# A delta rule in blocks of four tokens: forward substitution, state in PSUM, sums and additions on TensorE

## The edit

The state is held in PSUM with the key channel on the partition and (batch, value channel) on the free dimension, one sequence of 256 positions in 64 blocks of four. Ahead of the loop, forward substitution over the keys within each block (pair products on DVE, summed over keys by TensorE with a matrix of ones per head) makes the four tokens of a block independent given the block's start state; GpSimd does the same substitution for the values. In the loop DVE multiplies the PSUM state by each of four keys, TensorE sums over keys (`head_sum`) onto the injected values, DVE multiplies the four errors by the write keys, and TensorE adds them to the state with an identity matrix. ScalarE copies the errors out, DMAs pick one value channel each into the output layout, and GpSimd adds the next value and multiplies the gate. The joining of the halves goes. The loops are unrolled in the program where they were hardware loops. In the diff, removed bodies of the old engines' programs are cut (they are shown above).

```diff
     SLOT = 8
-    HALF = SEQ // 2
-    SLOTS = HALF // SLOT
+    STEP = 4
+    PAIRED = STEP * (STEP - 1) // 2
+    BLOCKS = SEQ // STEP
+    QUARTERS = 4
+    RUN = BLOCKS // QUARTERS
+    CHUNK = 8
+    CHUNKS = BLOCKS // CHUNK
+    WIDE = BATCH * HD
     CH = TOK // 512
     with Phase(nc, "da") as ph:
-        betaT, gateT = (ph.sb(x, [P, TOK]) for x in ("betaT", "gateT"))
-        vT = ph.sb("vT", [P, TOK + SLOT])
-        S = ph.sb("S", [P, 3, HD, BATCH])
-        out = sh.XNT[:].rearrange("p (b t) -> p b t", b=BATCH)
+        betaT, vT = (ph.sb(x, [P, TOK + SLOT]) for x in ("betaT", "vT"))
+        gateT = ph.sb("gateT", [P, TOK])
         rT = ph.sb("rT", [P, TOK])
         woT = ph.sb("woT", [P, P])
-        spread = ph.sb("spread", [P, HD, P])
+        head_sum = ph.sb("head_sum", [P, P])
 
         with Phase(nc, "ds") as ps:
             raw = ps.sb("raw", [P, 2, P])
@@ -2144,14 +2148,13 @@
 
                 @block.gpsimd
                 def _(pool):
-                    nc.gpsimd.memset(spread[:], 0.0).then_inc(zeroed, 1)
+                    nc.gpsimd.memset(head_sum[:], 1.0).then_inc(zeroed, 1)
                     pool.wait_ge(zeroed, 1)
-                    for k in range(HD):
-
-                        nc.gpsimd.tensor_copy(
-                            spread[:, k, :].rearrange("p (h d) -> p h d", d=HD),
-                            sh.ident[:].rearrange("p (h d) -> p h d", d=HD)[:, :, k:k + 1].broadcast_to([P, HEADS, HD])
-                        ).then_inc(spread_ok, 1)
+                    for n, (step, base) in enumerate(((-HD, 0), (HD, HD - 1))):
+                        nc.gpsimd.affine_select(out=head_sum[:], in_=head_sum[:], compare_op=ALU.is_ge, fill=0.0, base=base,
+                                                pattern=[[step, HEADS], [0, HD]], channel_multiplier=1 if step < 0 else -1
+                                                ).then_inc(spread_ok, 1)
+                        pool.wait_ge(spread_ok, n + 1)
 
                 @block.tensor
                 def _(pe):
@@ -2215,8 +2218,8 @@
                     nc.vector.tensor_scalar(n2[:], n2[:], 1e-24, None, ALU.max).then_inc(sqrt_in, 1)
                     for n in range(2 * CH):
                         dve.wait_ge(th_ok, n + 1)
-                        dst = (betaT, gateT)[n // CH]
-                        nc.vector.tensor_scalar(dst[:, (n % CH) * 512:(n % CH + 1) * 512], th[:, n % 2, :], 0.5, 0.5,
+                        dst, sign = ((betaT, -0.5), (gateT, 0.5))[n // CH]
+                        nc.vector.tensor_scalar(dst[:, (n % CH) * 512:(n % CH + 1) * 512], th[:, n % 2, :], sign, sign,
                                                 ALU.mult, ALU.add).then_inc(half_ok, 1)
                     dve.wait_ge(sqrt_ok, 1)
                     nc.vector.reciprocal(inv[:], norm[:]).then_inc(chain, 1)
@@ -2227,180 +2230,214 @@
                                                 .broadcast_to([P, 4, HEADS, HD]), ALU.mult).then_inc(unit_ok, 1)
 
                     dve.wait_ge(half_ok, CH)
-                    b, r = (x[:].rearrange("p (b t) -> p b t", b=BATCH) for x in (betaT, rT))
-                    nc.vector.memset(b[:, :, 0:1], 0.0)
+                    starts = betaT[:, 0:TOK].rearrange("p (b t) -> p b t", b=BATCH)
+                    nc.vector.memset(starts[:, :, 0:1], 0.0).then_inc(half_ok, 1)
+                    nc.vector.memset(betaT[:, TOK:TOK + SLOT], 0.0).then_inc(half_ok, 1)
+                    dve.wait_ge(half_ok, 2 * CH + 2)
                     for c in range(CH):
                         dve.wait_ge(r_ok, c + 1)
-                        two = slice(2 * c, 2 * c + 2)
-                        nc.vector.tensor_tensor(b[:, two, 1:SEQ], b[:, two, 1:SEQ], r[:, two, 0:SEQ - 1], ALU.mult)
+                        nc.vector.tensor_tensor(betaT[:, 512 * c + 1:512 * c + 513], betaT[:, 512 * c + 1:512 * c + 513],
+                                                rT[:, 512 * c:512 * c + 512], ALU.mult)
 
...
-            RUNS = (slice(0, 1), slice(1, 3))
+            by_block = [t.rearrange("p (b n i) -> p b n i", b=BATCH, i=STEP) for t in (
+                rT[:], betaT[:, 1:TOK + 1], vT[:, 1:TOK + 1], sh.XN[:].rearrange("p t c -> p (t c)"))]
+            keys, writes, v_next, values = by_block
+            pair_rest = ps.sb("pair_rest", [P, 2 * RUN * BATCH * PAIRED])
+            pair_first = sh.XNT[:, 0:2 * RUN * BATCH * PAIRED]
+            pair_cols = RUN * BATCH * PAIRED
+            prod, away = ps.sb("prod", [P, STEP, WIDE]), ps.sb("away", [P, STEP, WIDE])
+            picked = ps.sb("picked", [P, HD])
+            vhat = ps.sb("vhat", [P, 4, STEP, BATCH, HD])
+            errs = ps.sb("errs", [P, 2, HD, BATCH, CHUNK * STEP])
+            out = sh.XNT[:].rearrange("p (c b t) -> p c b t", c=CHUNKS, b=BATCH)
+            part_k, part_v = (ps.sb(x, [P, BATCH, RUN, STEP - 1]) for x in ("part_k", "part_v"))
+            state = ps.bank("state")
+            err = ps.bank("err", (P, 2, 2, 512))
+            pair_ps = ps.bank("pair_ps", (P, 3, 512))
+            (ready, pairs_ok, pair_mm, pair_kept, k_ok, v_copied, v_ok, vhat_ok, v_mm, prod_ok, err_mm, away_ok, state_mm,
+             kept, whole) = (ps.sem(x) for x in (
+                 "ready", "pairs_ok", "pair_mm", "pair_kept", "k_ok", "v_copied", "v_ok", "vhat_ok", "v_mm", "prod_ok",
+                 "err_mm", "away_ok", "state_mm", "kept", "whole"))
+            moved = [ps.sem(f"moved{i}") for i in range(2)]
+
+            def pairs(q):
+
+                t, at = (pair_first, q) if q < 2 else (pair_rest[:], q - 2)
+                return t[:, at * pair_cols:(at + 1) * pair_cols]
+
+            FIRST = (0, 3, 5)
+
+            def later(q, j):
+
+                lo = FIRST[j]
+                return pairs(q).rearrange("p (b n s) -> p b n s", b=BATCH, s=PAIRED)[:, :, :, lo:lo + STEP - 1 - j]
+
+            def quarter(x, q):
+                return x[:, :, RUN * q:RUN * (q + 1), :]
+
+            def spread_over(x, q, j):
+
+                return quarter(x, q)[:, :, :, j:j + 1].broadcast_to([P, BATCH, RUN, STEP - 1 - j])
+
+            def solve_step(eng, x, part, q, j, half):
+
+                rest = part[:, :, :, 0:STEP - 1 - j]
+                if half == 0:
+                    return eng.tensor_tensor(rest, later(q, j), spread_over(x, q, j), ALU.mult)
+                to = quarter(x, q)[:, :, :, j + 1:STEP]
+                return eng.tensor_tensor(to, to, rest, ALU.add)
 
             with nc.Block() as block:
                 @block.tensor
                 def _(pe):
...
+                    def inject(n, half):
+
+                        pe.wait_ge(vhat_ok, n + 1)
+                        reached(pe, kept, 2 * (n - 2) + half + 1)
+                        nc.tensor.matmul(err[:, n % 2, half, 0:2 * WIDE], head_sum[:],
+                                         vhat[:, n % 4, 2 * half:2 * half + 2].rearrange("p i b d -> p (i b d)"),
+                                         start=True, stop=False).then_inc(v_mm, 1)
+
+                    for q in range(QUARTERS):
+                        pe.wait_ge(pairs_ok, 3 * (q + 1))
+                        reached(pe, pair_kept, q)
+                        for c in range(3):
+                            ins = nc.tensor.matmul(pair_ps[:, c, :], head_sum[:], pairs(q)[:, c * 512:(c + 1) * 512],
+                                                   start=True, stop=True)
+                        ins.then_inc(pair_mm, 1)
+                    pe.wait_ge(ready, 2)
+                    nc.tensor.matmul(state[:, 0:WIDE], sh.ident[:], prod[:, 0, :], start=True, stop=True).then_inc(state_mm, 1)
+                    inject(0, 0)
+                    inject(0, 1)
+                    for n in range(BLOCKS):
+                        for i in range(STEP):
+                            pe.wait_ge(prod_ok, STEP * n + i + 1)
+                            ins = nc.tensor.matmul(err[:, n % 2, i // 2, i % 2 * WIDE:(i % 2 + 1) * WIDE], head_sum[:],
+                                                   prod[:, i, :], start=False, stop=i % 2 == 1)
+                            if i % 2 == 1:
+                                ins.then_inc(err_mm, 1)
+                        if n + 1 < BLOCKS:
+                            inject(n + 1, 0)
+                        for i in range(STEP):
+                            pe.wait_ge(away_ok, STEP * n + i + 1)
+                            ins = nc.tensor.matmul(state[:, 0:WIDE], sh.ident[:], away[:, i, :], start=False, stop=True,
+                                                   skip_group_check=True)
+                        ins.then_inc(state_mm, 1)
+                        if n + 1 < BLOCKS:
+                            inject(n + 1, 1)
+
+                @block.vector
+                def _(dve):
+                    nc.vector.memset(prod[:], 0.0).then_inc(ready, 1)
+                    nc.vector.tensor_reduce(picked[:], sh.ident[:].rearrange("p (h k) -> p k h", k=HD), AX.X, ALU.add,
```

(104 more changed lines are left out.)

## The computation

```python
def _L1_attn_b_ref(x, Wv, Wo, Wg, Wb):        # H = 16 heads of dd = 8
    rk = x.reshape(Bb, Tt, H, dd)
    rk = rk / jnp.maximum(jnp.linalg.norm(rk, axis=-1, keepdims=True), 1e-12)
    wk = jnp.pad(rk[:, :-1], ((0, 0), (1, 0), (0, 0), (0, 0)))
    v = (x @ Wv.T).reshape(Bb, Tt, H, dd)
    gate = jax.nn.sigmoid(x @ Wg.T)
    beta = jax.nn.sigmoid(x @ Wb.T)
    def step(S, inp):                          # S: (batch, head, key, value)
        rk_t, wk_t, v_t, g_t, b_t = inp
        pred = jnp.einsum('bhk,bhkd->bhd', wk_t, S)
        err = (v_t - pred) * b_t[..., None]
        S = S + wk_t[..., None] * err[..., None, :]
        o = jnp.einsum('bhk,bhkd->bhd', rk_t, S) * g_t[..., None]
        return (S, o)
    ...
    _, out = lax.scan(step, S0, xs)
    return out.reshape(Bb, Tt, Dd) @ Wo.T
```

## Baseline

| | us |
|---|---|
| median of 3 executions | 4124.23 (4118.46 to 4131.3) |
| span of the profiled execution | 4121.3 |
| PE busy / DVE busy / ACT busy / POOL busy | 3149.4 / 2605.9 / 1844.7 / 1376.2 |

### One profiled run, no edit

The page is one execution under the profiler, slowest core; times in us unless marked ns, Lnnn a source line. Parts: engine busy times, 40 slices in busy tenths (PEclk is TensorE's granted clock), DMA queues, the critical chain, the costliest instruction groups (busy, mean ns, idle before and its releaser), DMA issues. The chain is left out here.

```text
span 4121.3 us, 83593 instructions
## 1 busy us (share of the span) xinstructions
PE 3149.4 (76%) x22976; PEld 2492.7 (60%) x22976; DVE 2605.9 (63%) x7114; ACT 1844.7 (45%) x5281; POOL 1376.2 (33%) x2136
## 2 busy tenths in 40 slices
PE   6999999999995457999996375788886695443177
PEld 5888888888884345777775362555554473332156
DVE  5666666666664255666665154677775455999954
ACT  4555555555552124555553132566665343211123
POOL 2222222222222743444442760444443050000133
PEclk9999999999995679999997598899998797666588
DMA  8200000000001320000001320101111121000003
GB/s 137 34 1 4 4 0 4 4 0 4 4 0 47 90 70 9 5 3 3 5 7 35 91 82 0 31 25 37 32 32 27 42 62 27 0 0 0 0 21 92
DMA packets 159467, 110.47 MB, mean 27 GB/s; under 512 B 24624, under 2 KB 148800, under 8 KB 159104
## 3 DMA queue, kind: packets, MB, share of 16 engines
q1 hardware_dynamic: 145408, 81.46, 8.8%
q0 software_dynamic: 13184, 27.19, 1.9%
q10 hardware_dynamic: 768, 0.53, 0.1%
HBM read 45.86 MB, written 43.87 MB: 22 GB/s over the span
## 5 line engine op out<-in xcount | busy, mean ns | idle before, releaser
L351 POOL TENSOR_TENSOR aa_prob<-aa_prob,aa_inv 128x128 f32<-128x128 f32 (+1 forms) x512 | 248.5, 506 | 919.7 <-DVE aa_inv L567 919.7
L374 PE MATMUL aa_proj<-aa_xs,aa_w 128*128 128x256 f32 x1280 | 362.6, 398 | 13.7 <-DMA aa_w<-in_L_attn_a_W_qkv 12.3
L663 POOL TENSOR_TENSOR ab_prob<-ab_prob,ab_inv 128x128 f32<-128x128 f32 (+1 forms) x512 | 248.2, 506 | 334.4 <-DVE ab_inv L819 327.4
L787 ACT ACTIVATE ab_prob<-ab_ps_score,ab_low 128x128 f32<-128x128 f32 (+1 forms) x512 | 211.5, 424 | 303.6 <-PE ab_ps_turn L721 301.6
L482 ACT ACTIVATE aa_qkv<-aa_proj 128x512 f32<-128x512 f32 x384 | 229.3, 597 | 259.3 <-PE aa_proj L374 198.8
L1792 POOL TENSOR_TENSOR lm_sq<-lm_comp 128x512 f32<-128x512 f32 x128 | 161.2, 1259 | 268.3 <-DVE lm_comp L1958 255.8
L2261 PE MATMUL dr_bank<-da_rT,da_spread 128*128 (+1 forms) x256 | 95.6, 462 | 199.1 <-ACT dr_RW L2278 196.0
L374 PEld LDWEIGHTS aa_proj<-aa_xs,aa_w 128*128 128x128 f32 x1280 | 214.1, 191 | 45.9 <-issue 13.8
L540 DVE SCALAR_TENSOR_TENSOR aa_look<-aa_th_look,aa_ahead 128x384 f32<-128x384 f32 x256 | 183.0, 715 | 88.6 <-ACT aa_th_look L488 88.6
L813 DVE TENSOR_REDUCE ab_low<-ab_ps_score 128x1 f32<-128x128 f32 (+1 forms) x512 | 147.5, 351 | 140.2 <-PE ab_ps_score L714 140.2
L270 PE MATMUL n_turned<-ident,XN 128*128 128x128 f32 x256 | 55.1, 367 | 236.5 <-DVE XN L252 236.4
(11 more groups left out here) (520 smaller groups left out, 9467.2 us busy)
## 6 DMA issues: line engine op xcount, KB each, us to landing
rt_pairs<-rt_empty SPq DMA_DIRECT2D x2, 4615.0 KB, 43.9
lm_feat<-la_qk SPq DMA_DIRECT2D x64, 128.0 KB
rt_slots<-rt_empty SPq DMA_DIRECT2D x2, 2515.5 KB, 45.0
fa_xin<-rt_back SPq DMA_DIRECT2D x8, 512.0 KB, 7.2
fb_xin<-rt_back SPq DMA_DIRECT2D x8, 512.0 KB, 7.2
lm_staged<-la_stack SPq DMA_DIRECT2D x32, 128.0 KB, 2.2
lm_feat<-la_qk SPq DMA_DIRECT2D x256, 8.0 KB
XN<-rt_back SPq DMA_DIRECT2D x8, 512.0 KB, 5.9
```

The lines of the kernel that those rows point to most:

```text
L351: ins = nc.gpsimd.tensor_tensor(prob[:, h, a:b], prob[:, h, a:b], inv[:, h, t:t + 1].broadcast_to([P, b - a]), ALU.mult)
L374: ins = nc.tensor.matmul(proj[:, i * SEQ:(i + 1) * SEQ], w[:, m, :], xs[:, k, :], start=True, stop=True)
L663: ins = nc.gpsimd.tensor_tensor(prob[:, h, a:b], prob[:, h, a:b], inv[:, h, t:t + 1].broadcast_to([P, b - a]), ALU.mult)
L787: nc.scalar.activation(prob[:, h, a:b], ps_score[:, h, a:b], ACT.Exp, bias=low[:, h, t:t + 1], accum_out=total[:, h, t:t + 1]).then_inc(ex ...
```

## Measured

The edit saved 4.4% of the run time.

| | before | after |
|---|---|---|
| median, us | 4127.76 (4118.46 to 4131.91) | 3945.37 (3941.52 to 3955.29) |
| span of the profiled execution | 4121.3 | 3942.5 |

The ratio is 0.9561 with a 95% interval of 0.9542 to 0.958: 4.4% faster. The answer to the earlier trace rows is this table of the changed kernel, the busy time of each engine in four stretches: pair products, key solve, loop, and what lies behind it.

What follows compares the result with a forecast made beforehand. The serial DVE loop with joining and projection, 430 us, was taken to bound the kernel. Loop 182, preparation 38, tail 6 and projection 12 make about 238; with slack 180 us saved: 3944 us, range 3900 to 4025.

Steps and rivals of the forecast that it cites:

- 12 us of slack: Whole stage: terms sum to about 238 us against 430; "a little slack" makes the saving 180.
- one block: Loop: one round trip of four positions between DVE and TensorE, with hand-overs 2.85 us.
- 64 blocks: Loop: 64 round trips between DVE and TensorE, 182 us in all.
- ahead of the loop: New serial work: pair products and key solve, 18,400 DVE elements at 1 to 2 ns plus waits, first injection: 38 us.
- last chunk behind it: Behind the loop: the last chunk's DMA and two GpSimd operations, 6 us.
- projection: At the end of the stage: the projection alone, 12 us.
- DVE's pace: Loop: 0.2 us per 128-element DVE operation on PSUM, 0.3 until the last has landed; fourth product at 0.95 us.
- TensorE's order sets the block: Loop: after the fourth product its sum, next injection 0.43, four additions 0.85, latency 0.23; with hand-overs 2.85 us.
- The clock: Loop: TensorE nearly full with 2.6 us of work a block, so the 2.4 GHz level; old loop granted 0.66.
- GpSimd off the path: Loop: GpSimd lifts 512 elements per block in 1.3 us, beside DVE operations on PSUM, off the path.
- The feared case: Lifts, solves, outputs: 8.5 ns for all 50,000 elements, GpSimd alone 427 us, time 4175 us; slower given 0.04.

## Afterwards

### Why the prediction was right

The forecast was 3944 us in a range of 3900 to 4025, and 3945.37 was measured. The mechanism held: a serial DVE loop became 64 round trips between DVE and TensorE. That the number came out within 2 us is in part luck. The terms of the forecast add up to 238 us and 249.5 were measured; the 11.5 us that they missed (6.7 in the preparation, 3.0 in the tail, 2.6 in the loop, less 0.8 in the projection) were covered by 12 us of slack for which no reason was given, since a saving of 180 of the old 430 us allows 250. And the block came out at 2.86 us for 2.85 although the chain that it was worked out from is not the only one that sets it.

**Main cause.** 128 serial DVE rounds of 3.16 us (404 us) became 64 round trips between DVE and TensorE, one for each block of four positions, of 2.86 us (184.6 us), and joining the halves fell away; 45 us of preparation (products of the keys of a block, then the substitution over the keys on DVE, the key solve) and 9 us of tail (the last chunk's DMAs and two GpSimd operations) came in. From the first operation of the recurrence to the last of the projection that is 249.5 instead of 429.3 us, 180 less. That about half of a block's cost is paid once per block, whatever its tokens, is shown by blocks of two: 2.18 us for two tokens against 2.86 for four. A line through these two gives 0.34 us for each token and 1.50 us for the round trip. With 64 round trips more the loop grew from 185 to 282 us, and that kernel took 4013.0 us. By the same line, blocks of one token would need about 256 x 1.84 = 471 us in the loop, more than the old 404. This is an estimate from two points: if it holds, moving reductions and additions to TensorE pays only together with the blocks, but no run has blocks of one.

**The sum, term by term.**

| term | forecast us | measured us |
|---|---|---|
| one block | 2.85 | 2.86 |
| 64 blocks | 182 | 184.6 |
| ahead of the loop | 38 | 44.7 |
| last chunk behind it | 6 | 9.0 |
| projection | 12 | 11.2 |
| sum (forecast with its 12 us of slack: 250) | 238 | 249.5 |

The loop is 1.5 us longer than 64 x 2.86 because its first block took 4.58 us (see the clock below).

**DVE's pace.** The step that took 0.2 us per 128-element operation and 0.3 for the last one from a pair and a 512-element operation of the old trace held: four take 0.88 us.

**TensorE's order sets the block: right for this order, incomplete as a rule.** The step counted from the fourth product: its sum, the injection (0.43), four additions (0.85), latency. These terms end at 2.67 us, and 0.18 us of hand-overs that no row priced made them 2.85 (TensorE's work in a block, 8 x 0.21 + 2 x 0.43, is 2.54 us and not 2.6). The trace shows TensorE without a pause from the first sum on, which comes to the same 2.86 us. But by this chain alone a block without the injection would take 2.42 us. With both injections (the matmuls that add the next block's values, 0.85 us of TensorE work) left out, a block still took 2.75 us and the kernel 3936.6 us. What the step lacked is a second chain, shorter by only 0.11 us in that run and by 0.25 at most (an estimate: that run's own hand-overs were 0.14 us longer, for a reason that no run shows): first product, two sums, first error product, then the same four additions. With the injections moved behind the additions a block took 2.85 us, since they then delayed the next sums. Taking three of the four additions away, 0.64 us of work at the end that both chains share, gave 2.20 us and 3900.3 us. So the additions, not the injections, are what a shorter block has to start with.

**The clock.** The step that expected the 2.4 GHz level because TensorE is nearly full was right in its result: 0.99 granted in the loop, 0.66 in the old one. That a nearly full TensorE is needed for it is not shown: with blocks of two tokens TensorE was busy for 232.5 of the loop's 282.2 us and the loop was granted 0.99 as well. What the level is worth shows in the first block, which comes after 20.4 us without a matmul and whose sums ran at the 1.2 GHz level (granted 0.50 from 3539.65 to 3541.70 us):

```profile
3539.31 0.88 DVE L2358 TENSOR_TENSOR dr_prod<-da_rT,dr_state 128x128 f32<-128x128 f32 x4
3539.65 1.78 PEld L2316 LDWEIGHTS dr_err<-dr_prod,da_head_sum 128*128 128x128 f32 x8 [20.81 <-DVE dr_prod L2358]
3539.65 2.08 PE L2316 MATMUL dr_err<-dr_prod,da_head_sum 128*128 128x128 f32 x8 [20.41 <-DVE dr_prod L2358]
...
3543.89 0.88 DVE L2358 TENSOR_TENSOR dr_prod<-da_rT,dr_state 128x128 f32<-128x128 f32 x4 [1.64 <-PE dr_state L2324]
```

Its eight sum passes took 2.08 us where later ones take 1.16, and the block 4.58 us instead of 2.86. Had all blocks been like it, the loop would be about 64 x 1.72 = 110 us longer (an estimate), and more than half of the 180 us would be gone.

**GpSimd off the path: right.** The feared case was its slow rate of 8.5 ns an element, seen beside DVE operations that read only SBUF. In the new loop every DVE operation reads one operand from PSUM; GpSimd's lifts, which spread the next values over the value channels, take 1.17 us for 512 elements (2.3 ns an element), and DVE's error products all lie between 278 and 290 ns. The Trainium skill's page "SBUF — State Buffer", section "Who interferes with whom", says that a VectorE instruction with two SBUF inputs contends with a GpSimd instruction that reads SBUF and one with at most one SBUF input, outside the 2-port perf modes, does not. The traces here agree on both sides: in the loop nothing slows down, and in the preparation, where DVE has two SBUF inputs, its operations take up to 2.68 us.

The price of the feared case was a little low: lifts, substitution and outputs have 53,248 elements, which at 8.5 ns are 453 us and not 427.

**What was mis-sized: the preparation, 44.7 us for 38, and the tail, 9.0 for 6.** The forecast priced the key solve by DVE's elements alone and kept the interference for the loop, where there is none. It was ahead of the loop: the key solve has two SBUF inputs, and GpSimd's own substitution over the values and its first lifts run beside it. DVE operations that take 0.6 to 0.96 us without GpSimd took up to 2.68, and the solve 35.1 us. With GpSimd held back until the key solve had ended, the solve took 19.9 us. The loop then began only 3 us earlier, because GpSimd's part came in line, and the kernel took 3946.7 us, no less than the 3945.4 without that change. In the tail the eight DMA issues take 5.2 us one behind the other before the last one lands.

### What to carry to other kernels

A recurrence that goes back and forth between two engines is priced by its round trip: making k steps independent divides the 1.5 us here by k (seen for two and four), as long as the preparation (44.7 against 14.3 us for four and two tokens) grows less than the loop shrinks. Before removing work from a busy engine, look for the second chain: where two are 0.1 to 0.25 us apart, work that both share pays in full (0.66 us for 0.64) and other work hardly (0.11 us for 0.85). Let VectorE read one operand from PSUM where GpSimd has to work beside it, and look for stretches, short ones too, where both read SBUF.

### What was not expected of the hardware

- Nearly all of TensorE's time counted as busy in the loop (184.25 of 184.6 us), and yet a third less work moved the block only by 4%, and a quarter less, taken elsewhere, by 23%: the busy time does not tell which work is binding.
- Side by side with GpSimd, DVE's key solve took 35.1 us where it takes 19.9 alone, while the GpSimd operations that the loop's start has to wait for (six of its substitution and the first lift) need about 10.6 alone: running them in parallel won nothing over running them in sequence (45.0 against 42.0 us to the first sum).
- The 2.4 GHz level held through a loop in which TensorE stood idle for 50 of 282 us (0.99 granted with blocks of two tokens).
